# Sums ahead of products on TensorE, and another order of work ahead of the first scan

### What does this kernel compute?

```python
# first block: x + ssm(ctx, layernorm(x))
xin = einsum('ed,bld->bel', in_proj_w, ctx)               # in_proj
u = silu(causal_conv4(xin) + conv_b)                       # conv: four taps
dt_lo, Bm, Cm = split(einsum('ke,bel->bkl', x_proj_w, u))  # x_proj: 32 + 16 + 16 rows
delta = softplus(einsum('er,brl->bel', dt_proj_w, dt_lo) + dt_proj_b)
A = -exp(A_log)
state = state * exp(delta_t * A) + (delta_t * u_t) * B_t   # the scan, per token
y_t = (state * C_t).sum(n)
y = (y + D * u) * silu(layernorm(x) as z)
# second block: x + ffn(layernorm(x))
logits = x.reshape(b, -1) @ switch_w.T + switch_b; top 2 of 8 experts
o = sum_k gate_k * (gelu(xh @ w1_k + b1_k) @ w2_k + b2_k)
out = (x + o) @ w3.T + b3
```

### Which lines change?

1. From batch 1 on, `times_b` of the even state comes behind `sum_pair` in each slot, where it came ahead of it. In the last step of each half, the matmul ahead of the softplus moves from slot 3 into slot 2, behind the sums.
2. TensorE's start: 40 matmuls of ones ahead of the first in_proj; then the eight in_proj blocks, then the eight parts of x_proj, the matmul of the first softplus, the turn of B, the in_proj blocks 8 and 9, the turn of delta*u.
3. VectorE's start: the layer norm statistics of rows 3 to 7 move behind the eight convolutions, the last of them behind the first softplus. VectorE makes four diagonals (pairs 1 and 2) and GpSimd the other six (pairs 4, 5, 6) in step 0 and early step 1, from copies of B read back from DRAM.
4. The convolutions of blocks 8 and 9 move into slots 1 and 2 of step 0, and their first taps on ScalarE, with the two copies of delta*u, into slots 0 and 1.

```diff
@@ -37,6 +37,7 @@
 PE_PAIRS = (1, 2, 4, 5, 6)
+DVE_DIAGONALS = 2 * 2
 HALF_PAIRS = (2, 4, 6)
@@ -45,6 +46,7 @@
 FIRST_S = 2
+WARM = 40
 S, F0, F1, F2, YT, DU, M0, M1 = 0, 1, 2, 3, 4, 5, 6, 7
@@ -112,7 +114,7 @@
 
-        uses = [FIRST_S + 1, 2, 2, 1, 1, 1, 1, 1]
+        uses = [FIRST_S + 1, 2, 1, 2, 1, 1, 1, 1]
         self.use = {}
@@ -133,7 +135,7 @@
             if g + 1 < ALL:
-                self.add(b, t + 1 + conv_slot(st), "v", st)
+                self.add(b, t + 2, "v", st)
             self.add(b, t + 4, "zT", st)
@@ -560,7 +562,11 @@
 
-            return 1 + 32 * (c + 1) - (16 if on_pe(0, 2 * q) else 0)
+            return 1 + 32 * (c + 1) - (16 if by_dve(0, 2 * q) else 0)
+
+        def by_dve(c, n):
+
+            return c == 0 and on_pe(0, n) and diag_index(0, n) < DVE_DIAGONALS
 
@@ -640,7 +646,7 @@
             def load_bc(c, q):
-                for i, dst in ((N, Cb),) if c == 0 and on_pe(0, 2 * q) else ((0, Bb), (N, Cb)):
+                for i, dst in ((N, Cb),) if by_dve(c, 2 * q) else ((0, Bb), (N, Cb)):
                     e.dma_start(dst[:, 2 * q:2 * q + 2, :], bc_d[c:c + 1, i + 2 * q:i + 2 * q + 2, :]
@@ -909,13 +915,15 @@
                 e.wait_ge(bc_loaded[n // 2], bc_value(c, n // 2))
+                if c == 0:
+                    e.wait_ge(diag_done, 1 + DVE_DIAGONALS)
                 e.affine_select(out=Bb[:, n, :].rearrange("p (k t) -> p k t", k=TB), in_=Bb[:, n, :].rearrange("p (k t) -> p k t", k=TB),
...
             edges(0)
+            du_of(0, 1 + FIRST_S + 1)
             ln1_rstd(0)
-            du_of(0, 1 + FIRST_S + 1)
 
@@ -949,7 +957,7 @@
                             diagonal_b(c + 1, n)
-                        if j == 0 and at == SLOTS + q and c and on_pe(g, n):
+                        if j == 0 and at == SLOTS + q and on_pe(g, n) and not by_dve(c, n):
                             diagonal_b(c, n)
@@ -1031,8 +1039,9 @@
                 e.wait_ge(evac[S], 1 + rows_copied)
+                e.wait_ge(evac[YT], 1 + 1)
                 for k in range(TB):
-                    mm = e.transpose(dense[:, F2, k * N:(k + 1) * N], bcs[0:N, k * P:(k + 1) * P],
+                    mm = e.transpose(dense[:, YT, k * N:(k + 1) * N], bcs[0:N, k * P:(k + 1) * P],
                                      ident[P - 2 * N:P - N, P - 2 * N:P - N])
@@ -1074,33 +1083,34 @@
 
+
+            e.wait_ge(masks, 1 + MASKS)
+            for i in range(WARM):
+                e.matmul(dense[:, M1, 0:P], ones[:], ones[:], start=True, stop=True)
             e.wait_ge(ctx_loaded, 1 + 16)
...
                 first_in_proj(G, G, first_win[G], ctxs)
-                if G >= 2:
-                    first_x_proj(G - 2)
-            first_x_proj(J - 2)
-            e.wait_ge(first_ctx_loaded, 1 + 16)
-            e.wait_ge(win_loaded[0], 1 + 16)
-            e.wait_ge(evac[F0], 1 + 1)
-            first_in_proj(J, F0, win[:, 0], first_ctx)
-            first_x_proj(J - 1)
-            e.wait_ge(masks, 1 + MASKS)
+            for k in range(J):
+                first_x_proj(k)
             e.wait_ge(ident_step, 3)
             before_softplus(0, 0, FIRST_S)
-            e.wait_ge(win_loaded[1], 1 + 16)
-            e.wait_ge(evac[F1], 1 + 1)
-            first_in_proj(J + 1, F1, win[:, 1], first_ctx)
             turn_b(0, FIRST_S)
-            e.wait_ge(evac[F0], 1 + 2)
-            turn_du(0, F0)
+            e.wait_ge(first_ctx_loaded, 1 + 16)
+            for G, bank in ((J, F0), (J + 1, F2)):
+                e.wait_ge(win_loaded[G % 2], 1 + 16)
+                e.wait_ge(evac[bank], 1 + 1)
+                first_in_proj(G, bank, win[:, G % 2], first_ctx)
+            e.wait_ge(evac[S], 1 + FIRST_S + 1)
+            turn_du(0, S)
             times_b_at(2)
...
                 e.wait_ge(uD_done, 1 + g + 1)
+                if g == 0:
+                    e.wait_ge(diag_done, 1 + DVE_DIAGONALS)
                 for k in range(TB):
@@ -1191,10 +1201,10 @@
                         mm.then_inc(zT_done, 1)
-                    elif what == "v":
+                    elif what == "v" and conv_slot(st) == 1:
                         bo, th2, j2 = chunk_block(g + 1)
                         before_softplus(TH * bo + th2, j2, count(b, *name))
-                if b < NB and q != SLOTS - 1:
+                if b == 0 and q != SLOTS - 1:
                     times_b_at(N * g + 2 * q + 4)
@@ -1202,7 +1212,12 @@
                     sum_pair(g, q - 1)
-                if b < NB and q == SLOTS - 1:
+                for what, *a in PLAN.slots[b][t]:
+                    if what == "v" and conv_slot(st) == 2:
+
+                        bo, th2, j2 = chunk_block(g + 1)
+                        before_softplus(TH * bo + th2, j2, count(b, what, *a))
+                if b < NB and (b or q == SLOTS - 1):
                     times_b_at(N * g + 2 * q + 4)
@@ -1316,17 +1331,13 @@
                 silu_u(G, G, 1)
-            tap_one(J, F0, 0, 1, 0)
-            split_rows(0)
             exp_ln_table()
...
             e.wait_ge(masks, 1 + MASKS)
+            split_rows(0)
             softplus_a(0, 0)
             softplus_b(0, 0)
-            tap_one(J + 1, F1, 0, 1, 1)
-            copy_du(0)
-            copy_duT(0, F0)
             e.wait_ge(a_ready, 3)
@@ -1344,6 +1355,11 @@
                                      scale=Av[:, j * N + n:j * N + n + 1]).then_inc(dA_done, 1)
+                    if g == 0 and q == 0:
+                        copy_du(0)
+                        copy_duT(0, S)
+                    if g == 0 and q in (0, 1):
+                        tap_one(J + q, (F0, F2)[q], 0, 1, q)
                     if q == 0:
@@ -1375,7 +1391,7 @@
                             silu_u(J, F0, 2)
-                            silu_u(J + 1, F1, 2)
+                            silu_u(J + 1, F2, 2)
                         elif G < ALL:
@@ -1493,22 +1509,24 @@
                 first_conv(G, G)
-                first_ln1_stats(G)
-            first_conv(J, F0)
+                if G < 3:
+                    first_ln1_stats(G)
             e.wait_ge(a_ready, 2)
             e.tensor_scalar(Av[:], Av[:], -1.0, None, ALU.mult).then_inc(a_ready, 1)
+            for k in range(3, J - 1):
+                first_ln1_stats(k)
             softplus_c(0, 0, FIRST_S)
-            first_conv(J + 1, F1)
+            first_ln1_stats(J - 1)
 
...
                 e.tensor_tensor(Bb[:, n, :].rearrange("p (k t) -> p k t", k=TB), ident[:].unsqueeze(1).broadcast_to([P, TB, P]),
-                                dense[:, F2, 0:TB * N].rearrange("p (k n) -> p k n", k=TB)[:, :, n:n + 1]
+                                dense[:, YT, 0:TB * N].rearrange("p (k n) -> p k n", k=TB)[:, :, n:n + 1]
                                 .broadcast_to([P, TB, P]), ALU.mult).then_inc(diag_done, 1)
...
             for n in range(N):
-                if on_pe(0, n):
+                if by_dve(0, n):
                     diagonal_b(0, n)
@@ -1596,14 +1614,16 @@
                     e.wait_ge(bc_loaded[0], bc_value(0, 0))
-                    e.wait_ge(evac[F1], 1 + 2)
                     for n in (0, 1):
...
                 G, jc = g - 1 + AHEAD, (g - 1 + AHEAD) % J
-                conv = late(b, t, conv_slot(st)) and G < ALL
+                conv, bank = late(b, t, conv_slot(st)) and G < ALL, S
+                if g == 0 and q in (1, 2):
+
+                    conv, bank, G, jc = True, (F0, F2)[q - 1], J + q - 1, q - 1
                 if conv:
                     e.wait_ge(first_tap, 1 + G + 1)
-                    tap(G, 2, jc, S)
+                    tap(G, 2, jc, bank)
                 for n in (2 * q, 2 * q + 1):
@@ -1620,7 +1640,7 @@
                     if conv:
-                        tap(G, 1 - n % 2, jc, S)
+                        tap(G, 1 - n % 2, jc, bank)
                 if q == SLOTS // 2 - 1 and g + 1 < ALL:
```

### What did one profiled run look like?

One profiled execution on the slowest core, in us unless ns is written; L12 is line 12 of the kernel. 1 busy time (PEld: TensorE's weight loads), 2 busy tenths in 40 slices (PEclk: granted clock), 3 DMA queues, 4 the chain that ended last, 5 costly groups with the idle time before them and its releaser, 6 DMA issues.

```text
span 2452.3 us, 34926 instructions
## 1 busy us (share of the span) xinstructions
PE 2094.2 (85%) x11828; PEld 1319.2 (54%) x11828; DVE 2036.7 (83%) x2540; ACT 1609.0 (66%) x2381; POOL 1543.2 (63%) x1089
## 2 busy tenths in 40 slices
PE   6799889987968987997968997898896898798899
PEld 2677677765654553445655554444665465344344
DVE  5899699979887898989888799998888789899311
ACT  2677876766669869656758877855665856864500
POOL 0688687767765775667756676576775577577111
PEclk9899999999989988998989997899898998899899
DMA  5311615655513844565621554566461174467612
GB/s 175 131 35 61 233 52 173 196 183 198 189 52 112 285 154 128 167 217 194 238 81 69 196 212 143 160 223 203 154 233 29 57 259 145 156 214 281 226 56 73
DMA packets 201892, 388.94 MB, mean 159 GB/s; under 512 B 30801, under 2 KB 96337, under 8 KB 201714
## 3 DMA queue, kind: packets, MB, share of 16 engines
q1 hardware_dynamic: 198544, 386.23, 46.8%
q10 hardware_dynamic: 3170, 0.47, 0.1%
HBM read 352.56 MB, written 34.08 MB: 158 GB/s over the span
## 4 chain that ended last, share of the span: by engine, by line
PE 40%; DVE 21%; issue 18%; ACT 16%; POOL 3%; DMA 1%; DVEq 1%; SPq 0%; ACTq 0%; POOLq 0%
DVE h L1619 10%; PE dense L1238 10%; PE dense L1060 8%; PE dense L1046 6%; ACT dA L1345 5%; PE dense L1000 4%; DVE dense L1595 3%; ACT L1314 3%; PE dense L1221 3%; POOL h L942 2%; PE dense L1012 2%; DVE u L1458 2%; PE dense L1163 2%; PE dense L1067 2%; ACT hs L1432 1%
## 5 line engine op out<-in xcount | busy, mean ns | idle before, releaser
L942 POOL TENSOR_TENSOR h<-h,Cb 128x1024 f32<-128x1024 f32 x512 | 1209.3, 2363 | 371.7 <-DVE h L1619 345.6
L1345 ACT ACTIVATE dA<-delta,Av 128x512 f32<-128x512 f32 x1024 | 699.8, 716 | 352.9 <-DVE h L1619 350.2
L1619 DVE TENSOR_TENSOR_SCAN h<-dA,dense 128x512 f32<-128x512 f32 x512 | 596.3, 1204 | 84.6 <-PE dense L1060 75.4
L1619 DVE TENSOR_TENSOR_SCAN h<-dA,state,dense 128x512 f32<-128x512 f32 x512 | 627.9, 1264 | 23.2 <-PE dense L1060 9.1
L1060 PE MATMUL dense<-ident,h 128*128 128x128 f32 x4096 | 577.1, 291 | 33.0 <-POOL h L942 32.9
L1060 PEld LDWEIGHTS dense<-ident,h 128*128 128x128 f32 x4096 | 505.7, 152 | 161.1 <-issue 88.0
L1046 PE MATMUL dense<-Bb,duT 128*128 128x128 f32 x2432 | 364.8, 299 | 171.4 <-DVE h L1619 166.7
L1595 DVE TENSOR_TENSOR dense<-dense,Bb 128x512 f32<-128x512 f32 x720 | 458.2, 682 | 0.8
L1046 PEld LDWEIGHTS dense<-Bb,duT 128*128 128x128 f32 x2432 | 322.1, 207 | 253.2 <-issue 251.4
L1238 PE MATMUL dense<-w3h,xT 128*128 128x512 f32 x832 | 383.6, 597 | 0.8 <-DVE xT L1576 0.8
L936 POOL COPY state<-h 128x2 f32<-128x2 f32 x256 | 47.5, 186 | 311.2 <-DVE h L1619 309.4
(11 more groups left out here) (169 smaller groups left out, 2051.4 us busy)
## 6 DMA issues: line engine op xcount, KB each, us to landing
sww<-in_sw SPq DMA_DIRECT2D x167, 512.0 KB, 4.2
Cb<-bc_scratch SPq DMA_DIRECT2D x64, 512.0 KB, 6.6
Bb<-bc_scratch SPq DMA_DIRECT2D x59, 512.0 KB, 5.0
w3h<-in_sw SPq DMA_DIRECT2D x52, 512.0 KB, 8.8
w3h<-in_w3T SPq DMA_DIRECT2D x52, 512.0 KB, 5.2
row<-x_scratch SPq DMA_DIRECT2D x40, 512.0 KB, 4.5
xz<-in_x SPq DMA_DIRECT2D x64, 256.0 KB, 4.4
xt<-in_x SPq DMA_DIRECT2D x64, 256.0 KB, 4.2
```

Of the source, the lines that this page charges most:

```text
L942: e.tensor_tensor(h[:, s:s + 2, :], h[:, s:s + 2, :], Cb[:, 2 * q:2 * q + 2, :], ALU.mult).then_inc(prod_done, 1)
L1345: e.activation(dA[:, i % RA, :], delta[:, st % 2, :], ACT.Exp, scale=Av[:, j * N + n:j * N + n + 1]).then_inc(dA_done, 1)
L1619: e.tensor_tensor_scan(h[:, 2 * ((PAIRS * g + q) % RH) + n % 2, :], dA[:, (N * g + n) % RA, :], dense[:, BANKS.bank[("product", g, n)], :] ...
```

### How fast was the old version?

| | before |
|---|---|
| time, median of 3 | 2456.9 us (2456.63 to 2459.13) |
| profiled execution: time, span | 2453.99 us, 2452.3 us |
| TensorE busy | 2094.2 us (85%) |
| VectorE busy | 2036.7 us (83%) |
| ScalarE busy | 1609.0 us (66%) |
| GpSimd busy | 1543.2 us (63%) |
| granted TensorE clock, mean | 0.935 |
| first scan starts | 79.45 us |

### Faster or slower?

The edit saved 2.3% of the run time.

The kernel after takes 2398.91 us (2394.82 to 2403.78) against 2456.77 us of before: the ratio is 0.9768 (0.9743 to 0.9792), 57.9 us less.

The account below looks back on a forecast made before the run. The prediction took VectorE and TensorE to bound each other in batches 1 to 3. From 2457 us it subtracted 20 for the waits and 5 for the start, giving 2432 us, range 2410 to 2448.

Parts of the forecast that it names:

- the sum waits behind a product that waits for a scan: Batches 1 to 3: a TensorE product waits for the scan freeing its bank, delaying the sum VectorE needs; 64.9 us waited.
- not every sum waits behind a product, so a third of the 64.9 us, 20 us: Batches 1 to 3: of the scans' 64.9 us of waits for sums, about a third, 20 us, would be saved.
- moved products come too late: Strongest way to end slower: products about 0.5 us late for scans in 72 cases, 36 us, near 2473; slower 0.07.
- the start gains 5 us: Kernel start: first scan at about 70 instead of 79.45 us; step 0 takes back about half; net 5 us.
- the warm clock: Kernel start: first three matmul passes take 0.97 us each, later ones 0.46; warmed, first in_proj saves about 2 us.

### Why was the prediction right in direction and too small?

**The main cause of the measured time.** It is a fixed chain that each of 24 steps went through, and the change breaks it at one place. In slot 2, TensorE made the product for state 8 ahead of the sums. That product overwrites the PSUM bank that state 5 is scanned from, so it could start only when the scan of state 5 ended. Behind it came the sum of u*D and the sum of pair 0, and VectorE could not start the scan of state 6 until pair 0 was summed, since h holds three pairs. So after the scan of state 5, VectorE stood for product plus two sums, less the 1.27 us of inputs that it made itself. In one such step, in batch 2: product 2.05 us, sum of u*D 1.06 us, sums of two pairs 3.20 us, of which the scan needs the first 8 of 16 passes, and VectorE waited 3.70 us. In four of the 24 steps the whole chain ran at the full clock, and VectorE waited 1.53 us. (In the last steps of the three halves the clock was full too, and the waits were 0.88, 0.88 and 2.44 us.) The sums of that step of batch 2, then such a step at the full clock:

```profile
1264.89 1.06 PE L1105 MATMUL dense<-ident,uD 128*128 128x128 f32 x4
1265.74 3.20 PE L1060 MATMUL dense<-ident,h 128*128 128x128 f32 x16
```
```profile
720.58 1.13 PE L1046 MATMUL dense<-Bb,duT 128*128 128x128 f32 x8 [1.21 <-DVE h L1619]
721.55 0.60 PE L1105 MATMUL dense<-ident,uD 128*128 128x128 f32 x4
721.98 1.91 PE L1060 MATMUL dense<-ident,h 128*128 128x128 f32 x16
723.16 1.22 DVE L1619 TENSOR_TENSOR_SCAN h<-dA,dense 128x512 f32<-128x512 f32 x1 [1.53 <-PE dense L1060]
```

With only that product moved behind the sums, the kernel took 2398.62 us, 58.8 less (ratio 0.9765, 0.9746 to 0.9783), the same as the full change (2398.91 us, 57.9 less). The waits ahead of the scan of state 6 fell from 66.9 to 3.2 us. With all the other products moved and this one left, the kernel took 2457.4 us (ratio 1.0001) and these waits stayed, at 71.4 us.

**Step "the sum waits behind a product that waits for a scan": right.** It is the mechanism, and the row that the prediction took as its example, a scan waiting 3.70 us behind a product that takes 2.05, is a case of this chain.

**Step "not every sum waits behind a product, so a third of the 64.9 us, 20 us": this is the term that failed.** The discount was a guess on how mixed the waits are. They are not mixed: before, 66.9 of 72.9 us of the scans' waits for TensorE stood at one state of one slot, in steps 16 to 23, 32 to 39 and 48 to 55. The same product stood ahead of the awaited sum in every one of these 24 steps, so nearly the whole was to be had: with that product alone moved, 63.7 us of waits went and 58.8 us of time. In the full change 15.8 us of them are left. Sorting the waits by their place in the step would have told this from the trace of before.

**The clock of these steps was left out.** Standing for the scan of state 5, TensorE lost its clock in one step of batch 3: after 3.31 us without work the granted clock was 0.50, the product took 2.04 us instead of 1.13, and the 16 passes of the sums 3.10 instead of 1.91; product and first 8 passes lie on VectorE's path. Fourteen of 24 such products took over 1.6 us; with the product moved, one did. With it alone moved, the mean granted clock rose from 0.935 to 0.952 and TensorE's busy time fell from 2094.2 to 2058.3 us with the same work. The Trainium skill, page "TensorE: Matmul & The Clock Gate", section "What's actually happening", says that an idle array falls to 1.2 GHz and gets 2.4 GHz back with activity. The traces of that step agree: 0.50 after the 3.31 us of idle time, 1.00 with the product moved, where TensorE was busy for 5.68 of 6 us. How much of the gain is clock can be estimated. At 1.53 us, the wait at the full clock, all 24 would have waited 37 us; so about 30 of the 66.9 us of waits came of the half clock. The order gains without it, too: over the 24 steps the mean granted clock was 0.913 before and 0.914 in the full change, and these steps became 40.7 us shorter. With the one product moved it was 0.949, and they became 54.1 us shorter.

**The softplus matmul had no term at all.** The prediction put nothing, without a reason, for its move from slot 3 to slot 2 in the last step of each half. Alone it made the kernel 2437.61 us, 19.8 less (ratio 0.992, 0.9901 to 0.9938): VectorE's waits for the softplus fell from 40.7 to 25.2 us. With the product of state 8 moved as well, the kernel took 2389.39 us, 66.8 less, so the two moves share some of their gain.

**Step "moved products come too late": small, but there.** In the kernel after, scans wait 9.3 us for products, 1.0 us before. With the product of state 8 and the softplus matmul moved and the other products left ahead, the time was 2389.39 us (ratio 0.9732), 9.5 us less than the full change. The traces show where: the first seven steps of the three halves with products gained 50.4 us there and 38.0 in the full change. The scans' waits for products are only part of it. TensorE's clock goes the same way: over the 24 steps it was 0.945 there and 0.914 in the full change, and with the other products alone moved it was 0.897, where before had 0.913. That this is the path of the loss is argued and not shown. Its size is about 10 us by these figures, and not settled; the full change was not run with only these other products put back.

**Step "the start gains 5 us": the amount was not reached, and the step that failed is the warm clock.** The prediction had the matmuls of ones save 2 us of the first in_proj. They end at 23.3 us, and the data is there at 17.49 us. With them, the first block ends at 26.84 us; without them at 22.72 us, though its first passes take double time. So they cost 4 us instead of saving 2, and most of what the four diagonals and the later convolutions gained went there. With the start changed alone the kernel took 2458.44 us (ratio 1.0002). Without the matmuls of ones, the first scan starts at 70.9 and step 1 at 97.8 us, 4.6 us earlier than before. That is about the 5 us that the prediction gave, but it had the 2 us of the clock in them, and delta came 0.6 us earlier instead of 1.5. So the rest of the start gained more than it was given, and that the two figures are so near is in part luck.

### What carries over to other kernels?

Where an engine waits many times for the same line, sort the waits by their place in the step before taking a share of the total. If they all stand at one place, follow that one wait back: here it led through a product that held a buffer sum behind it in TensorE's order. On an engine that works in program order, put what frees a buffer ahead of what needs one. A warm-up that is still running when the data arrives costs its overhang, less what the warm clock gives back, here 5.7 less 1.6 us: end it before the first load lands, or leave it out. Here the passes of ones ran at the faster pace from about 17.0 us on, ahead of the data; no run tried a shorter warm-up.

### What did the runs show of the hardware?

The first matmul passes of the program take about double time while the listed granted clock is 1.00. In the kernel without the matmuls of ones, the first 12 passes take 6.88 us: the first four start 0.85 to 0.98 us apart, the fifth 0.59 us behind the fourth, the others 0.43 us apart. They lie in part in this stretch of the windows view (columns as above):

```profile
17.00:20.00 3.00, 2.51 (x3) 1.17 (x4) 0.00 (x0) 0.00 (x0) 0.00 (x0) 1.00 1.40 133
```

The first record of the clock in that trace begins at 20.50 us, and ahead of it the view gives 1.00. So at the very start, the pace of the passes tells the clock better than the listed value. The 80 passes of ones took 11.83 us: about the first 25 started 0.21 us apart, those behind them 0.11, so the clock did rise while they ran, at about 17.0 us. The 64 passes of the eight in_proj blocks then took 27.63 us, against 29.19 without the ones: 1.6 us gained for a start 5.7 us later.

The length of a single wait does not tell the level. Ahead of the product of state 8 TensorE stood 1.21 us in two steps of batch 2 before the change; behind it the product took 2.05 us in the one (granted clock 0.50) and 1.13 us in the other (1.00).
